# Eight layers on one core: the first two batches of each layer are normalised by the layer before it

## The diff under test

The norm of the first two batches of a layer (`AHEAD = 2`) leaves its first steps. The layer before does it in its last steps, as batches `NB` and `NB + 1` of its own norm: statistics to the scaled rows `xn`, but not the transpose, which stays with the layer that uses it. The first layer still normalises its own first two, and the last one normalises none ahead. Before the statistics of such a batch VectorE waits until the layer has written that row of the residual (`own_rows`).

```diff
+AHEAD = 2
+
+
+def normed(b, first=False, last=False):
+
+    return not isinstance(b, int) or (0 if first else AHEAD) <= b < NB + (0 if last else AHEAD)
+
+
+def row_of(b):
+
+    return b % NB if isinstance(b, int) else b
+
+
+def own_rows(eng, b, res_done, base):
+
+    if isinstance(b, int) and b >= NB:
+        eng.wait_ge(res_done, base + b - NB + 1)
...
# mlstm
-                if h == 0 and live(s + 2):
+                if h == 0 and normed(s + 2, first=True):
                     n.normalise(eng, s + 2, s + 2, u)
...
-                if live(s + 3):
+                if normed(s + 3, first=True):
...
                     if h == 5:
+                        own_rows(eng, s + 3, res_done, 0)
                         n.stats(s + 3, v1)
...
# experts
-                    if i == 0 and live(s + 3):
-                        n.normalise_act(eng, s + 3, g + 3, (par + 3) % 2, shift_done, g + 4)
+                    if i == 0 and normed(s + 3):
+                        n.normalise_act(eng, s + 3, g + 3, (par + 3) % 2, shift_done, g + 4 - AHEAD)
...
-                    if i == 0 and live(s + 4):
+                    if i == 0 and normed(s + 4):
+                        own_rows(eng, s + 4, res_done, base)
                         n.stats(s + 4, par % 2)
...
# gated layer, its VectorE part
-                if live(s + 6):
+                if normed(s + 6, last=last):
+                    own_rows(eng, s + 6, res_done, base)
                     n.stats(s + 6, u)
...
# attention
-                if live(s + 5) and h == at["stats"][0]:
+                if normed_here(s + 5) and h == at["stats"][0]:
+                    own_rows(eng, s + 5 - base, res_done, base)
                     n.stats(s + 5 - base, v1)
...
-                if h == at["xn"] and live(s + 5):
+                if h == at["xn"] and normed_here(s + 5):
                     if cross:
-                        after(eng, added, s + 4)
+                        after(eng, added, min(s + 4, NB))
                     n.normalise(eng, s + 5 - base, s + 5, v1)
...
+            if normed_here(s + 5):
+                n.power(eng, s + 5, v1)
             if live(s + 5):
                 b = s + 5
-                n.power(eng, b, v1)
```

More of the change, by code:

```diff
@@ L170, in stats @@
         for j in range(J):
-            st = nc.vector.bn_stats(e.ln_st[:, u, j, :], e.x_res[:, bass.ds(b * J + j, 1), :].rearrange("p a d -> p (a d)"))
+            st = nc.vector.bn_stats(e.ln_st[:, u, j, :], e.x_res[:, bass.ds(row_of(b) * J + j, 1), :].rearrange("p a d -> p (a d)"))
         st.then_inc(self.stats_done, 1)
@@ L200, in normalise @@
         for j in range(J):
-            x = e.nc.vector.tensor_scalar(e.xn[:, u, j, :], e.x_res[:, bass.ds(b * J + j, 1), :].rearrange("p a d -> p (a d)"),
+            x = e.nc.vector.tensor_scalar(e.xn[:, u, j, :], e.x_res[:, bass.ds(row_of(b) * J + j, 1), :].rearrange("p a d -> p (a d)"),
                                           e.ln_mv[:, u, j, 0:1], e.ln_rstd[:, u, j:j + 1], ALU.subtract, ALU.mult)
@@ L217, in normalise_act @@
         for j in range(J):
-            x = e.nc.scalar.activation(e.xn[:, u, j, :], e.x_res[:, bass.ds(b * J + j, 1), :].rearrange("p a d -> p (a d)"), ACT.Identity,
+            x = e.nc.scalar.activation(e.xn[:, u, j, :], e.x_res[:, bass.ds(row_of(b) * J + j, 1), :].rearrange("p a d -> p (a d)"), ACT.Identity,
                                        bias=e.ln_shift[:, u, j:j + 1], scale=e.ln_rstd[:, u, j:j + 1])
@@ L777, in body @@
                         hidden(g, par, i)
-                    if i == 0 and live(s + 4):
+                    if i == 0 and normed(s + 4):
+                        own_rows(eng, s + 4, res_done, base)
                         n.stats(s + 4, par % 2)
-                    if i == 1 and live(s + 4):
+                    if i == 1 and normed(s + 4):
                         n.moments(eng, g + 4, par % 2)
@@ L793, in body @@
                         weigh(g + 2, par % 2)
-                    if i == 4 and live(s + 4):
+                    if i == 4 and normed(s + 4):
                         n.shift(eng, g + 4, par % 2, shift_done)
@@ L806, in body @@
                 v = (par + 1) % 2
-                if live(s + 4):
+                if normed(s + 4):
                     n.power(eng, g + 4, par % 2)
@@ L850, in receptance, with layer @@
     R_BANK, K_BANK, V_BANK, T_BANK = 0, 2, 4, 6
-    def layer(occasion, earlier, before):
+    def layer(occasion, earlier, before, last):
         base = occasion * NB
@@ L900, in body @@
                     n.evacuate(eng, g + 3, v1, bank[T_BANK], 0, rk_ps, g + 2)
-                if live(s + 5):
-                    n.normalise_act(eng, s + 5, g + 5, v1, shift_done, g + 6)
+                if normed(s + 5, last=last):
+                    n.normalise_act(eng, s + 5, g + 5, v1, shift_done, g + 6 - AHEAD)
             steps(eng, *PIPE, body)
@@ L984, in attention @@
     row = lambda b: bass.ds((b - base) * J, J)
+    normed_here = lambda b: normed(b - base)
     n = Norm(e, sem, earlier - base)
@@ L1259, in body @@
             for h in range(AH):
-                if live(s + 5) and h == at["stats"][0]:
+                if normed_here(s + 5) and h == at["stats"][0]:
+                    own_rows(eng, s + 5 - base, res_done, base)
                     n.stats(s + 5 - base, v1)
-                if live(s + 5) and h == at["stats"][1]:
+                if normed_here(s + 5) and h == at["stats"][1]:
                     n.moments(eng, s + 5, v1)
-                if live(s + 5) and h == at["stats"][2]:
+                if normed_here(s + 5) and h == at["stats"][2]:
                     n.variance(eng, s + 5, v1)
@@ L1746, in hybrid_kernel @@
                 layer = forms[kind](occasion, earlier, before, [lambda eng, i=i: clear_attention(e, eng, i) for i in range(4)])
-            elif kind in forms:
+            elif kind == "M":
                 layer = forms[kind](occasion, earlier, before)
+            elif kind == "R":
+                layer = forms[kind](occasion, earlier, before, place == len(LAYERS.split()) - 1)
             else:
```

## What the kernel has to compute

```python
def _layernorm(x, axis=-1, eps=1e-05):
    m = jnp.mean(x, axis=axis, keepdims=True)
    v = jnp.var(x, axis=axis, keepdims=True)
    return (x - m) / jnp.sqrt(v + eps)
...
x = x + mlstm(_layernorm(x))        # A: 8 heads of 64, causal decay
x = x + experts(_layernorm(x))      # M: 8 experts, the 2 best weigh, and a shared one
x = x + rope_attention(_layernorm(x))   # B: 16 heads of 8
x = x + experts(_layernorm(x))      # M
x = x + attention(_layernorm(x))    # C: 16 heads of 8
x = x + gated_ffn(_layernorm(x))    # R: sigmoid(r) * (relu(k)**2 @ W_v), with the token before
x = x + cross_attention(_layernorm(x))  # D: 512 given keys and values, plus its own input
x = x + gated_ffn(_layernorm(x))    # R
```

## The kernel as it stood

| | |
|---|---|
| median of three runs | 3998.08 us (3980.19 to 4007.1) |
| the profiled execution | 4016.89 us, span 4015.0 us |
| TensorE busy | 3756.2 us, 94% |
| VectorE busy | 2971.7 us, 74% |
| ScalarE busy | 2183.1 us, 54% |
| GpSimd busy | 1544.1 us, 38% |
| mean granted clock of TensorE | 0.947 |

### One profiled run, no edit

How to read it: one execution, slowest core, us unless ns; L and a number is a source line. 1 busy time by engine, 2 the same in 40 slices (tenths; PEclk the granted TensorE clock), 3 DMA queues, 4 the chain that set the end, 5 groups by cost and what they waited for, 6 DMA issues and landing times.

```text
span 4015.0 us, 94371 instructions
## 1 busy us (share of the span) xinstructions
PE 3756.2 (94%) x28272; PEld 2542.4 (63%) x28272; DVE 2971.7 (74%) x7803; ACT 2183.1 (54%) x4713; POOL 1544.1 (38%) x2997
## 2 busy tenths in 40 slices
PE   6999999799997999998999799999879999999998
PEld 4777777698884656556888655555563444444438
DVE  3777777588876888865888677788548888888855
ACT  4666666333322666664333156666643777777775
POOL 2344344365444555533444444444252122112106
PEclk8999999799996999988999889999986999999999
DMA  4111111122214444431222244444111111111101
GB/s 128 54 42 53 53 42 53 43 78 81 84 64 89 90 93 93 89 67 54 85 84 82 68 94 89 92 95 97 22 25 40 33 34 29 33 34 32 31 9 42
DMA packets 129908, 251.06 MB, mean 63 GB/s; under 512 B 25333, under 2 KB 105117, under 8 KB 105501
## 3 DMA queue, kind: packets, MB, share of 16 engines
q1 hardware_dynamic: 125380, 245.77, 23.8%
q10 hardware_dynamic: 4288, 2.24, 0.2%
HBM read 208.75 MB, written 39.19 MB: 62 GB/s over the span
## 4 chain that ended last, share of the span: by engine, by line
PE 57%; DMA 13%; DVE 4%; issue 3%; SPq 1%; ACT 1%; POOL 1%; DVEq 0%; ACTq 0%; POOLq 0%
PE bank L642 12%; PE bank L1109 10%; DMA bounce_m<-arena 9%; PE bank L1094 9%; PE bank L1077 6%; PE bank L653 6%; PE bank L1080 3%; DMA arena<-bounce_m 2%; PE bank L1154 2%; DVE arena L1274 1%; PE bank L1173 1%; DMA bounce<-arena 1%; SPq L1392 1%; PE bank L228 1%; PE bank L1142 1%
## 5 line engine op out<-in xcount | busy, mean ns | idle before, releaser
L1204 ACT ACTIVATE arena<-bank 128x512 f32<-128x512 f32 x2048 | 1155.4, 597 | 631.5 <-PE bank L1094 604.8
L1276 DVE TENSOR_REDUCE arena<-bank 128x2 f32<-128x512 f32 x1024 | 683.4, 681 | 254.5 <-PE bank L1080 238.9
L1094 PE MATMUL bank<-arena 75*128 75x256 bf16 x4096 | 798.7, 277 | 45.8 <-DMA arena<-bounce_m 39.6
L1274 DVE TENSOR_REDUCE arena<-bank 128x1 f32<-128x512 f32 x1024 | 663.8, 686 | 158.4 <-PE bank L1077 149.5
L1109 PE MATMUL bank<-arena 128*32 128x256 f32 x8192 | 659.4, 398 | 3.3 <-ACT arena L1212 2.8
L642 PE MATMUL bank<-arena,w 128*128 128x256 f32 x2304 | 567.2, 386 | 5.5 <-POOL arena L813 4.1
L1094 PEld LDWEIGHTS bank<-arena 75*128 75x128 bf16 x4096 | 387.7, 99 | 265.5 <-ACT arena L1204 59.1
L193 POOL TENSOR_TENSOR ln_rstd<-ln_var,neg_half 128x2 f32<-128x2 f32 x256 | 179.3, 700 | 800.3 <-DVE ln_var L188 796.9
L696 ACT ACTIVATE arena<-bank 128x512 f32<-128x512 f32 (+1 forms) x320 | 177.9, 556 | 564.1 <-PE bank L642 529.4
L642 PEld LDWEIGHTS bank<-arena,w 128*128 128x128 f32 x2304 | 416.1, 192 | 62.0 <-issue 7.9
L1080 PE MATMUL bank<-arena 72*128 72x256 bf16 x2048 | 416.6, 290 | 34.0 <-DMA arena<-bounce 27.9
(11 more groups left out here) (159 smaller groups left out, 5841.0 us busy)
## 6 DMA issues: line engine op xcount, KB each, us to landing
arena<-bounce_s SPq DMA_DIRECT2D x64, 1024.0 KB, 4.7
arena<-bounce SPq DMA_DIRECT2D x288, 192.0 KB
arena<-bounce SPq DMA_DIRECT2D x576, 64.0 KB
arena<-bounce_f SPq DMA_DIRECT2D x32, 1024.0 KB, 4.6
bounce<-arena SPq DMA_DIRECT2D x160, 192.0 KB, 2.1
x_res<-L_attn_a_x SPq DMA_DIRECT2D x4, 1024.0 KB, 9.8
out<-x_res SPq DMA_DIRECT2D x32, 128.0 KB, 1.7
bounce_m<-arena SPq DMA_DIRECT2D x96, 24.0 KB, 7.8
```

The costliest lines, as they stand in the source:

```text
L1094: x = nc.tensor.matmul(bank[ST + (h * UH + m) % 2][:, t * T:(t + 1) * T], kk, qs[0:STACK + M_ROWS, u4, h, :], start=True, stop=True)
L1204: nc.scalar.activation(weights[:, w0:w0 + 2, :].rearrange("p t q -> p (t q)"), bank[ST + (h * UH + m) % 2][:, :], ACT.Exp).then_inc(exp_do ...
L1274: o = nc.vector.tensor_reduce(e.a_max[:, u, h * J + m:h * J + m + 1], src[:, :], X, ALU.max)
L1276: o = nc.vector.tensor_reduce(e.a_max[:, u, h * J:(h + 1) * J], src[:, :].rearrange("p (t k) -> p t k", k=T), X, ALU.max)
```

## A guess before measuring

The prediction took batch 0's norm to stand alone on the chain at layer seams; 2 x 3.35 + 2 x 2.85 + 4.4 + 4, about 21 us, 19 net after give-back, made 3979 us, between 3962 and 3997; within 1% 0.91.

## Measured

The edit hardly moved the run time (-0.36%).

| | before | after |
|---|---|---|
| median of 20 runs | 3998.93 us | 3984.29 us |
| ratio, 95% interval | 1 | 0.9964 (0.9948 to 0.998) |
| span of the profiled execution | 4015.0 us | 3981.9 us |
| busy TensorE, VectorE, GpSimd | 3756.2, 2971.7, 1544.1 us | 3740.7, 2964.3, 1540.1 us |

The medians differ by 14.6 us; the ratio, which is estimated from the runs and not from the two medians, says 14.4 us, between 8 and 21 us.

A forecast was written before the change was run, and what follows sets the result against it.

The forecast's parts named there:

- about 21 us of boundaries: Seams between layers: 2 x 3.35 + 2 x 2.85 + 4.4 + 4 us saved, 0.5%.
- give-back of one or two microseconds: Last steps of the layer before: moved VectorE work, about 3 us per seam, costs one or two microseconds in all.
- The chain's start: Attention-to-experts seam: the chain runs from the last residual at 1835.86 to the first transpose at 1839.21.
- The term of 3.35 us for each expert layer: Seam into each of two expert layers: the norm from statistics to scaling leaves the chain, saving 3.35 us.
- The term of 2.85 us for each of the two attention layers: Seam into each attention layer: the chain from 2266.32 to the transpose at 2269.17 goes, saving 2.85 us.
- The terms of 4.4 and 4 us for the two gated layers: Seams into gated layers: first projection 6.0 us after the residual, 1.5 remain, 4.4 go; about 4 at the last.
- Nothing was forecast at the boundary into the cross attention: Seam into the cross attention: no saving, as the chain goes through keys and values, 3.40 us of loading, splits and stores.
- The way to the other side: Two plain attention layers: delayed maxima open two more 9.01 us waits each; 36 us lost against 21 gained, 4013 us.
- forecast net time of 19 us less: Whole kernel: about 21 us saved at seams, less what comes back in the last steps; 3979 us.

The follow-up runs named there:

- second measurement: The changed kernel run once more, nothing altered, against the kernel before: 3986.37 us, ratio 0.9942 (0.9919 to 0.9966).
- first pair of traces: One profiled execution each of the kernel before and the changed kernel, spans 4015.0 and 3981.9 us.
- four traces with the moved work: Two of the changed kernel, one each with batch 0's norm put back once and three times: 3984.29, 3986.37, 4012.73 and 4041.88 us.
- second traces: Both kernels profiled once more, unaltered: before 4005.41 us, span 4003.6 us; after 3986.37 us, span 4017.2 us.

## Review

### Why the prediction was nearly right, and which of its steps missed

The main cause of the gain: at six of the seven boundaries batch 0's norm, a chain over VectorE, GpSimd and VectorE or ScalarE, stood between the last residual and the first transpose, and TensorE waited for it; at the two gated layers batch 1's norm also stood ahead of the first projection. Done in the layer before, this work is gone from there, and the six boundaries went from 98.6 to 76.4 us (means of two traces each). The time fell by 14.6 us of 3998.93 in the medians (8 to 21 us by the ratio's interval), and by 23 us (14 to 32 us) by the ratio of a second measurement. With batch 0's norm done once more at these boundaries, and the moved work left where it was, the ratio to the kernel before was 1.0007 and the gain was gone; with three such norms it was 1.0078, 31 us above the kernel before.

Point by point:

- The forecast was 3979 us, within 1%, from about 21 us of boundaries less 2 us given back. Measured were 3984.29 us. The boundaries gave 22.2 us against a sum of 20.8, with the attention terms 1.5 us too small in all and the gated ones 0.4 us too large.
- The chain's start, given as the last residual, was the start of the statistics, 0.03 to 0.04 us later; that changes no term.
- The term of 3.35 us for each expert layer was nearly right: 3.8 us (14.1 to 10.3) and 3.2 us (14.1 to 10.9).
- The term of 2.85 us for each of the two attention layers was about right for the second (2.7 us in the first pair of traces, 3.5 in the second) and too small for the first: 31.5 to 27.7 us in the first pair, 31.3 to 27.0 in the second. The prediction counted the chain to the transpose alone. Behind it the two projections ran faster too, as the rows in the last section show.
- The terms of 4.4 and 4 us for the two gated layers were 4.0 and 4.0 us (means of two traces). The first left 1.5 us for a transpose and a copy, and 2.0 us stayed, for two transposes and a copy. At both gated layers the norms of two batches stood interleaved ahead of the first projection, and both batches are moved.
- Nothing was forecast at the boundary into the cross attention, and nothing came beyond its spread: 40.9 and 42.8 us before, 41.8 and 43.0 us after. There keys and values are loaded, split and stored first; in the kernel before, the store of batch 0's operand was issued behind nine loads of them (2990.72 to 2993.72 us) and took 15.84 us to land.
- The step that missed, as far as it can be seen, is the give-back of one or two microseconds in the last steps. Where these can be compared, nothing came back: 42.8 and 42.7 us over the last five residuals of the first expert layer, 131.4 and 131.4 us over the last seven of the cross attention, and no more than 0.3 us, in the means of two traces each, over the last seven of the first, the second expert and the first gated layer. The norms of further batches are missing in those steps of the kernel before, so that the moved ones take their place. In the two plain attention layers a few us stay possible; the first measurement leaves room for them, as its gain of at most 21 us lies under the 22 us of the boundaries, and the second, of 14 to 32 us, does not ask for them.
- The way to the other side, two more waits of 9 us for the maxima in each plain attention, 36 us in all, did not come: TensorE's waits for them sum to 39.6 and 34.3 us in the kernel before, and to 34.9 to 46.3 us in four traces with the moved work. The bodies of these layers can't tell, as they scatter by up to 26 us (577 to 603 us for the second one, over both kernels), the longer ones at a lower granted clock.

The forecast net time of 19 us less lies between the two measured gains; with their intervals of 13 and 18 us it can't be told from 21 us, so that the time alone would not have shown which of the two was right.

The difference of the two profiled executions, 33.1 us, would have misled. It holds 5.9 us in the first layer ahead of any boundary (764.5 against 758.6 us to its last residual), which in the second traces went the other way (759.9 before, 767.4 after).

That TensorE was busy for 94% before and after tells nothing of such boundaries: the 22 us that they lost are about half a per cent of the span. The Trainium skill, in "Trainium Kernel Development and Optimization", section Performance Expectations, calls matmul busy time a bad metric of how close a kernel is to roofline, because matmuls are pipelined; no run here tests that reason.

### What to carry to other kernels

Where phases are kept apart by a wait for the last result, look at the chain right behind that wait: whatever needs only early results (here the norm of the first two batches) can be done in the phase before, where its engines have room, and the boundary shrinks by about the length of that chain, here by 2.7 to 4.3 us. It does so only where that chain is the one that ends last; beside a longer one, as the keys and values here, nothing was won. A change of half a per cent is judged boundary by boundary and over many runs, for two executions of one kernel differed by 35 us.

### What the runs showed of the hardware

The wait at a boundary also costs matmul speed just behind it. The chain into the first plain attention in the kernel before:

```profile
1199.47 0.70 POOL ln_rstd L193
...
1201.06 0.42 PE bank L228 x2
...
1202.13 1.19 PE bank L1154 x2
1203.32 0.87 PE bank L1156 x2
```

and in the kernel after:

```profile
1185.19 0.45 PE bank L247 x2
...
1186.29 0.67 PE bank L1177 x2
1186.96 0.45 PE bank L1179 x2
```

The two projections took 2.06 us and then 1.12 us. TensorE had been busy for 0.01 of the 3.30 us before, and the granted clock was 0.76 during the transpose and 0.50, its lower level of 1.2 GHz, during the projections; without that pause it was still 1.00, 2.4 GHz, in both, and 0.78 in the 2.5 us behind them. Of 3.8 us won at that boundary 0.94 us is this.

Inside the plain attention layers the granted clock differs from one execution to the next (0.90 to 0.93 over the whole body of the second one in the two traces of each kernel, with the same matmuls), and the body by 26 us. In the longest, TensorE was busy for 560.56 us and not 540.35 for these matmuls; why the clock was lower there stays open. That spread of one layer is larger than the whole effect of this change.
